# Attention and mixture-of-experts kernel: the order of stack loads and row-maximum transfers in SyncE's queue, and the spread of the scratch clears

### Which function is being tuned?

```python
def ffn(x):                              # 4 x 1024 x 128, 16 heads of 8
    h = layernorm(x, g1, b1)
    q, k, v = split_heads(h @ Wq), split_heads(h @ Wk), split_heads(h @ Wv)
    attn = softmax(einsum('bqhd,bkhd->bhqk', q, k) / sqrt(8))
    x = x + merge_heads(einsum('bhqk,bkhd->bqhd', attn, v)) @ Wo
    xt = layernorm(x, g2, b2).reshape(-1, 128)
    wts, idx = top_k(softmax(xt @ Wg), 2)          # 8 experts, 2 for each token
    wts = wts / sum(wts)
    ye = gelu(xt @ W1[e] + b1[e]) @ W2[e] + b2[e]  # for each expert e, inner size 512
    return x + sum(wts * ye[idx])

x = x + 0.5 * ffn(layernorm(x))
x = x + retention(layernorm(x))          # causal, decay 0.96875
x = x + 0.5 * ffn(layernorm(x))
```

### What was edited?

In SyncE's program of the attention phase, `load_stacks` for group g+2 is issued ahead of `stack_max` for the second half of group g, no longer behind it. The 52 clears of the row scratch, which were spread over groups 0 to 5 (8 or 9 in each), are spread over step -1 and groups 0 to 6 (6 or 7 in each). The number and size of all transfers stay.

```diff
                 load_stacks(layer, 0)
                 for g in range(-1, GROUPS):
+                    if g + 2 < GROUPS:
+                        load_stacks(layer, g + 2)
                     if g >= 0:
                         stack_max(layer, g, 1)
-                    if g + 2 < GROUPS:
-                        load_stacks(layer, g + 2)
                     if g < 0:
                         for c in range(2, 6):
                             write_parts(layer, c)
@@
                     if g < 0:
                         for c in range(6, CHUNKS):
                             write_parts(layer, c)
-                    if layer == 0 and 0 <= g < 6:
-                        clear_rows(range(CLEARS * g // 6, CLEARS * (g + 1) // 6))
+                    if layer == 0 and g < 7:
+                        clear_rows(range(CLEARS * (g + 1) // 8, CLEARS * (g + 2) // 8))
```

### What does the profiler show before the change?

How to read it: one execution, slowest core, us unless ns; L and a number is a source line. 1 busy time by engine, 2 the same in 40 slices (tenths; PEclk the granted TensorE clock), 3 DMA queues, 4 the chain that set the end, 5 groups by cost and what they waited for, 6 DMA issues and landing times. The chain is left out here.

```text
span 1897.3 us, 41418 instructions
## 1 busy us (share of the span) xinstructions
PE 1715.8 (90%) x15628; PEld 753.4 (40%) x15628; DVE 1499.2 (79%) x2306; ACT 1398.5 (74%) x2709; POOL 645.5 (34%) x1036
## 2 busy tenths in 40 slices
PE   4899999999999998997486899999999999998994
PEld 2222232223223236897373222232232223237894
DVE  4999999999999963543555999999999999935444
ACT  4499989898898895443335699988988898884441
POOL 4700033243144242574024500132433243133763
PEclk9899999999999999999697999999999999999997
DMA  3332422110010014685103200100100110033776
GB/s 117 116 110 103 174 102 103 39 42 21 21 43 24 19 38 134 186 259 166 64 1 100 87 21 22 33 26 21 44 21 21 32 49 21 4 102 124 222 240 201
DMA packets 93205, 155.15 MB, mean 82 GB/s; under 512 B 29713, under 2 KB 56849, under 8 KB 93009
## 3 DMA queue, kind: packets, MB, share of 16 engines
q1 hardware_dynamic: 83920, 133.78, 22.3%
q0 software_dynamic: 9088, 18.76, 2.8%
HBM read 93.93 MB, written 56.44 MB: 79 GB/s over the span
## 5 line engine op out<-in xcount | busy, mean ns | idle before, releaser
L1012 DVE TENSOR_REDUCE nmax<-ps 128x2 f32<-128x1024 f32 x1024 | 1179.7, 1213 | 75.4 <-PE ps L1578 73.0
L837 ACT ACTIVATE pbuf<-ps 128x512 f32<-128x512 f32 x2048 | 1106.7, 596 | 115.5 <-PE ps L1564 94.0
L1593 PE MATMUL ps<-pbuf,vst 128*32 128x256 f32 x8192 | 652.7, 391 | 19.8 <-ACT ct L814 19.8
L1578 PE MATMUL ps<-ks,qs 48*128 48x512 bf16 x2048 | 396.0, 385 | 29.7 <-DVE nmax L1012 21.1
L1564 PE MATMUL ps<-qs,ks 51*128 51x512 bf16 x2048 | 407.7, 386 | 0.4
L1593 PEld LDWEIGHTS ps<-pbuf,vst 128*32 128x32 f32 x8192 | 163.4, 108 | 393.3 <-issue 223.4
L1564 PEld LDWEIGHTS ps<-qs,ks 51*128 51x128 bf16 x2048 | 103.6, 92 | 407.4 <-ACT pbuf L837 351.4
L544 POOL CAST nm<-negm 128x16 bf16<-128x16 f32 x64 | 13.1, 205 | 699.9 <-DVE negm L1020 699.9
L886 ACT ACTIVATE mh<-ps,wt 128x256 f32<-128x256 f32 x312 | 126.3, 471 | 147.5 <-PE ps L1702 147.2
L674 POOL DMA_INDIRECT y_scratch<-ysb,goes x156 | 151.7, 973 | 86.9 <-DVE ysb L1365 51.9
L1702 PE MATMUL ps<-mx,wt 128*128 128x256 f32 x624 | 153.0, 389 | 3.1 <-DVE mx L1347 3.1
(11 more groups left out here) (236 smaller groups left out, 1222.0 us busy)
## 6 DMA issues: line engine op xcount, KB each, us to landing
wt<-in_w SPq DMA_DIRECT2D x78, 578.0 KB, 4.2
rows_scratch<-wt SPq DMA_DIRECT2D x52, 417.5 KB, 4.6
part_scratch<-qkv SPq DMA_DIRECT2D x32, 384.0 KB, 2.6
ks<-part_scratch SPq DMA_DIRECT2D x384, 32.0 KB
qs<-part_scratch SPq DMA_DIRECT2D x384, 32.0 KB
xt<-rows_scratch SPq DMA_DIRECT2D x78, 130.0 KB
qkv<-y_scratch SPq DMA_DIRECT2D x16, 512.0 KB, 7.0
y_scratch<-ysb,goes POOLq DMA_INDIRECT x156
```

The lines of the kernel that those rows point to most:

```text
L837: act.activation(pbuf[:, step % 3, u, :], ps[:, s_bank(i), :], ACT.Exp, scale=SCALE).then_inc(s_taken, 1)
L1012: dve.tensor_reduce(nmax[:, half, kh, 4 * j + 2 * u:4 * j + 2 * u + 2], ps[:, bank:bank + 2, :], AX.X, ALU.max, negate=True).then_inc(max_ ...
L1578: last = mm(ps[:, bank + hb, :], qs[G % 3][rows, pair, first:first + P], ks[G % 3][rows, pair, kh * 512:kh * 512 + 512], start=True, stop= ...
L1593: last = mm(ps[32 * u:32 * u + 32, PV_BANK, cut], vst[G % 2][:, s % 8, u, :], pbuf[:, (G * 16 + s) % 3, u, cut], start=(s % 8 == 0 and par ...
```

### What were the times without the change?

| | before |
|---|---|
| median of 3 runs | 1898.88 us (1896.92 to 1899.28) |
| the profiled execution's own time, and its span | 1899.28 us, 1897.3 us |
| busy: TensorE matmul, VectorE, ScalarE, GpSimd | 1715.8 (90%), 1499.2 (79%), 1398.5 (74%), 645.5 us (34%) |
| granted TensorE clock, mean | 0.968 |
| row maxima, L1012 (VectorE) | 1024, 1179.7 us |
| exponentials, L837 (ScalarE) | 2048, 1106.7 us |
| DMA, mean over the span | 82 GB/s |

### Faster or slower?

The edit cost 0.68% of the run time.

The changed kernel took 1913.28 us (median of 5 runs, 1912.44 to 1916.20), the kernel before 1899.28 us (5 runs, 1896.92 to 1905.57): a ratio of 1.0068, 95% interval 1.0047 to 1.0091. It is slower by 14 us; 6 were forecast.

What follows compares the result with a forecast made beforehand. Attention was taken as bound by VectorE's row maxima, with TensorE nearly as full. To 1898.9 us came 5.5 for group 0 of the first layer and 0.5 for the second: 1905 us, range 1901 to 1909.5.

Steps and rivals of the forecast that it cites:

- the loads: Group 0 of each layer: the 24 loads now ahead of the transfer take 8.4 us, from 4.19 us for 12.
- the ordinary group: Attention groups other than group 0: loads and transfer take 15 us against 18.2 us of maxima, leaving about 3 us of slack.
- clears and transfer: Group 0: 6 clears of 0.88 us each take 5.3 us (first layer only); the transfer takes about 6.5 us with landing.
- the moment of need: Group 0: scores of step 8 due at 106.2 us in the first layer, near 1085.8 us in the second.
- the buffers: Group 0, first layer: two pairs of banks in hand save VectorE about 1 us of TensorE's 6.3 us stand.

### Why was the prediction wrong?

The direction and the place were right, the size was not: 6 us were forecast, 14 measured. The forecast expected the transfer of a group's second-half row maxima into the query stack to come too late in group 0 of each layer, because the loads, and in the first layer 6 clears, are now issued ahead of it. Below, the offset is the start of the instruction with which VectorE combines the maxima of a half, less its start in the kernel before; its growth behind a wait is taken from the first such instruction to the next.

- **Main cause of the outcome.** SyncE issues its transfers in one order, and in group 0 of each layer it arrives late, behind the last writes of split queries and keys. With 24 loads, and in the first layer 6 clears, now ahead of the transfer of the row maxima, the maxima reach the query stack after TensorE needs them for the scores of step 8, the first of the second half. TensorE stood 9.4 us in the first layer and 2.7 in the second. With the early clears and the new order in group 0 alone the kernel lost as much as with the whole change (1913.87 against 1913.28 us); with the new order of loads everywhere but in group 0, and the old clears, it took 1900.70 us, ratio 0.9995.
- **Right: the ordinary group has slack for the loads.** The forecast left it 3 us. With the landing put 1.4 us behind the end of the last issue, as measured in group 0 (113.37 to 114.77 us), the smallest slack of such a group in the changed kernel was 3.3 us, an estimate. All 15 other groups of a layer together moved the offset by 0.1 us, and nothing was gained there.
- **Mis-sized: the loads.** 24 were put at 8.4 us, twice the 4.19 us of one half; in the kernel before the other half took 4.87, and all 24 took 9.1 (98.82 to 107.92). Behind the clears they took 10.7 us (97.48 to 108.19), 2.3 more than forecast. The clears are not the whole reason: with the order changed and the clears left where they were, the 24 took 9.8 in the first layer. The second layer, with no clears, took 8.6.
- **Right: clears and transfer.** Six clears were put at 5.3 us and took 5.4; the transfer from transpose to landing was put at 6.5, of which the rows at hand, of issues alone, showed 5.1, and took 6.5 (108.24 to 114.77) in the first layer, 6.55 in the second.
- **Mis-sized: the moment of need.** It was taken as 1 us ahead of the end of the half's maxima, 107.2 us, so 106.2. But the maximum that ends at 107.2 is already the first of step 8; the half's last one ends at 106.1, and the kernel before started the scores of step 8 at 104.78 us, 1.4 earlier than the forecast has it, and at 1084.38 in the second layer, again 1.4 earlier than the 1085.8 forecast. Counted from there the data came 10.0 us late (114.77) in the first layer, where 6.3 was forecast: 2.3 from the loads and 1.4 from the need. In the second they came 3.1 us late (1099.16, less the 11.67 us of offset that the layer started with), where 1.0 was forecast: 1.4 from the need, the rest from a start 0.4 us later and loads 0.2 us longer. TensorE's waits were shorter, 9.4 and 2.7 us, because in this execution it came 0.6 and 0.4 us late to them.
- **Mis-sized: the buffers.** They were to save VectorE 1 us in the first layer and half of the 1.0 in the second. Before, VectorE started the first maximum of step 8 1.23 us after TensorE started the scores; behind the wait 1.14 us. With a load order that made a wait of 1.7 us and left the clock at 1.00 just behind it, the distance was 0.72. So the banks save about 0.5 us at full clock, and the half clock took 0.4 of that. (The forecast's own difference, 6.3 less 1, is 5.3, not 5.5.)
- **Missing: the clock.** No term stood for it. Behind the waits the granted clock was 0.50, and score pairs took 0.61 in place of 0.39 us. With idle matmuls over all 128 rows in the first layer's wait the clock stayed at 1.00, and the growth of the offset behind it shrank from 1.89 to 0.24 us; with 12 idle matmuls over 48 rows in the second layer's wait it stayed at 1.00 too, and the growth shrank from 2.65 to 0.24 as well. That is about 4 us of the 17.7 us that group 0 of both layers lost. It is read from single executions: the kernel with the 128-row filler took 1911.64 us, within the noise of 1913.28. The Trainium skill, page "TensorE: Matmul & The Clock Gate", section "HAM oscillation — how this bites in real kernels", tells of a kernel whose waits for DMA leave the matmuls that follow at half rate. The trace agrees, with the 0.61 in place of 0.39 us.
- **The sum.** 12.1 us were lost in group 0 of the first layer and 5.7 in the second. They are, to 0.2 us, the lateness of the data, 10.0 and 3.1 us, and the growth of the offset behind the waits, 1.9 and 2.65. The profiled execution ends 14.9 us later, so 2.5 came back in the last mixture phase. Why is open: of the six other variants five gave back 1.5 to 3.0 us there and one lost 0.3.
- **Reorder and clears do not add up.** The clears alone cost nothing that can be measured (ratio 1.001, interval 0.9993 to 1.0026), the order alone 5.5 us, both together 14. Before, the last issue of the transfer ended at 98.78 us; 1.4 us later, at about 100.2 (an estimate), its data were there, 4.6 us ahead of the scores at 104.78. The clears alone moved the landing to about 106.3 (an estimate of the same kind), 6.1 later, and the order alone to 108.62, 8.4 later. Both together moved it to 114.77, by the sum of the two. But the 4.6 us of slack come off once: alone, the two leave 1.5 and 3.8 us of lateness, together 10.0. With the clears alone no wait was seen, since in that execution TensorE, at a granted clock of 0.50 to 0.65 from 87 to 99 us, came to step 8 only at 108.07 us; what 1.5 us would cost is lost in the scatter of the runs. Whether the clears' traffic slows a transfer behind it is open: the transpose right behind them took 4.5 us to the next step where 2.3 is usual, but in another run a transpose of the second layer, with no clears and a DMA share of 0.00 from 1094 to 1096 us, took 4.2.

### What carries over to other kernels?

In a queue of one order, judge a move by the stage where that queue arrives last, not by the steady loop; here 15 of 16 groups had room for it, and one paid for all. Slack is spent once: two moves that are each harmless, or nearly so, can cost more together than their sum. And a new wait on TensorE can cost more than its length: here the half clock behind waits of 9.4 and 2.7 us cost about 1.7 and 2.4 us more.

### What did the runs show of the hardware?

- A wait of TensorE for a transfer was followed by a lower clock each time that nothing filled it: six waits of 1.7 to 9.4 us in three kernels (the changed one, the order alone, group 0 alone), after which the offset grew by 1.7 to 2.7 us. Where there was no wait it grew by 0.01 to 0.10. With waits of 1.7 us (order alone) and 2.4 us (group 0 alone, second layer) the first pairs behind still took 0.39 us, and the clock fell after them.
- The busy share of the profile does not tell the clock. In the first layer's wait 48x128 by 48x512 bf16 matmuls back to back, with TensorE busy for the whole stretch, were granted 0.99 from 106 to 109 us and 0.50 from there on, the level that standing still had too; 128x128 by 128x512 ones, 36 of them in 7.94 us, were granted 1.00. But 12 of the 48-row matmuls, 2.76 us in the second layer's wait, were followed by 1.00, where standing still for 2.71 us was followed by 0.50. What tells these stretches apart, the rows, the length or chance, is not settled by one execution of each. The same page of the Trainium skill, section "What's actually happening", has the gate follow how busy the engine has been recently. Here a busy share of 100% from 109 to 120 us went with the lower level.
- Executions of nearly the same program differ by a few microseconds through the clock where TensorE is thinly used, at the end of step -1: between 87 and 96 us it was 1.00 in the kernel before and 0.50 to 0.65 in the run with the clears alone, from 87 us on, though the first transfer that differs was issued at 92 us. Across that fall the offset rose by 5 us. It may be part of why the kernel before ranged from 1893.8 us (mean granted clock 0.970) to 1905.6 us (0.962) in 25 runs; that was not tested.
- A delay ahead of a wait for a transfer costs nothing: TensorE came 3 us later to the wait in one run and the data landed at the same 114.5 us.
